# Self-attention: masking queries by two one-input operations on GpSimd, and ScalarE's scale from a register

## What was changed

The mask of a pair of heads was one two-input operation on 128 x 2 x 128 elements, with `head_of16` broadcast along the columns. It becomes two operations on 128 x 128 elements with one input, a per-partition scalar from `head_of` and a constant 1.0; the semaphore is raised after the second. ScalarE loads the scale once into a register ahead of the loop, and the scaled maximum and the exponential of every step take it from there instead of from the 128 x 1 column `sim_scale`; the bias of the exponential stays a column.

```diff
             def sa_mask(t, pair):
 
-                h, half = 2 * pair, 2 * pair // HH
-                g.tensor_tensor(QM[:, h:h + 2, :], QT1[:, half, t * P:(t + 1) * P].unsqueeze(1).broadcast_to((P, 2, P)),
-                                head_of16[:, h % HH:h % HH + 2].unsqueeze(2).broadcast_to((P, 2, P)), ALU.mult).then_inc(signal("sa_qm"), 1)
+                for h in (2 * pair, 2 * pair + 1):
+                    mm = g.tensor_scalar(QM[:, h, :], QT1[:, h // HH, t * P:(t + 1) * P], head_of[:, h % HH:h % HH + 1], 1.0, ALU.mult, ALU.mult)
+                mm.then_inc(signal("sa_qm"), 1)
...
             act_chunks(qkv_chunk)
+            act.wait_ge(signal("keep_r"), 1)
+            sim_reg = act.alloc_register("sim_scale_bits")
+            act.reg_load(sim_reg, sim_scale[0:1, 0:1].bitcast(I32))
+
             def sa_exponentials(k):
...
-                s.activation(nms[:, i:i + 1], nmx[:, i:i + 1], ACT.Copy, scale=sim_scale[:, 0:1]).then_inc(signal("sa_nms"), 1)
+                s.activation(nms[:, i:i + 1], nmx[:, i:i + 1], ACT.Copy, scale=sim_reg).then_inc(signal("sa_nms"), 1)
...
                 s.activation(EX[:, i, :], sa_bank[k % SAS].rearrange("p a n -> p (a n)"), ACT.Exp,
-                             bias=nms[:, i:i + 1], scale=sim_scale[:, 0:1], accum_out=rsum[:, i:i + 1]).then_inc(signal("sa_exp"), 1)
+                             bias=nms[:, i:i + 1], scale=sim_reg, accum_out=rsum[:, i:i + 1]).then_inc(signal("sa_exp"), 1)
```

## The program it belongs to

```python
h1 = _ln(x, ln1_g, ln1_b)
x = _attn(h1, h1, a1_wq, a1_wk, a1_wv, a1_wo, a1_bo, d_q1, d_k1, d_v1, d_w1) + x
...
def _attn(x, ctx, wq, wk, wv, wo, bo, dq, dk, dv, dw):
    q = (x @ wq).reshape(b, n, H, DH).transpose(0, 2, 1, 3)
    ...
    sim = jnp.einsum('bhid,bhjd->bhij', _fq(q, dq, 128.0, 8), _fq(k, dk, 128.0, 8)) * SCALE
    attn = jax.nn.softmax(sim, axis=-1)
    out = jnp.einsum('bhij,bhjd->bhid', _fq(attn, dw, 0.0, 8), _fq(v, dv, 128.0, 8))
    out = out.transpose(0, 2, 1, 3).reshape(b, n, D)
    return out @ wo + bo
```

## Where the time went without the edit

| | |
|---|---|
| time, median of 3 (range) | 1344.92 us (1344.31 to 1346.18) |
| profiled execution: its time, its span | 1345.41 us, 1343.7 us |
| busy in 700 to 850 us: PE, VectorE, ScalarE, GpSimd | 104.29, 147.58, 129.20, 120.22 us of 150 |
| row maximum, VectorE L1427 | 256 times, about 1208 ns each |
| exponential, ScalarE L1089 | 256 times, 1205 ns each |
| scaled maximum, ScalarE L1085 | 256 times, 294 ns each |
| rounding, GpSimd L518 | 256 times, 1122 to 1130 ns each |
| mask of two heads, GpSimd L508 | 128 times, 681 ns each |

### One profiled run, no edit

How to read it: one execution, slowest core, us unless ns; L and a number is a source line. 1 busy time by engine, 2 the same in 40 slices (tenths; PEclk the granted TensorE clock), 3 DMA queues, 4 the chain that set the end, 5 groups by cost and what they waited for, 6 DMA issues and landing times.

```text
span 1343.7 us, 19798 instructions
## 1 busy us (share of the span) xinstructions
PE 1037.3 (77%) x6991; PEld 586.9 (44%) x6991; DVE 967.5 (72%) x1719; ACT 754.0 (56%) x1384; POOL 617.8 (46%) x566
## 2 busy tenths in 40 slices
PE   5788888888899996676766667766754566699998
PEld 3566655565566652222222222222222344355565
DVE  2768999998222246999999999999984898522211
ACT  2556666655411246888888888888872444312110
POOL 2344453554200004887888787887862544400000
PEclk7889999999999997555566655566555777799999
DMA  7700001100000001666766666767670000000000
GB/s 198 175 5 1 1 22 64 48 1 1 1 0 0 29 34 32 148 141 136 142 141 142 137 141 139 142 142 138 142 148 5 1 1 1 0 0 16 16 16 16
DMA packets 308300, 89.50 MB, mean 67 GB/s; under 512 B 292395, under 2 KB 306669, under 8 KB 307949
## 3 DMA queue, kind: packets, MB, share of 16 engines
q1 hardware_dynamic: 308205, 88.28, 30.0%
HBM read 16.31 MB, written 4.83 MB: 16 GB/s over the span
## 4 chain that ended last, share of the span: by engine, by line
PE 31%; POOL 30%; issue 20%; DVE 12%; POOLq 3%; ACT 3%; DMA 1%; SPq 1%; DVEq 0%; ACTq 0%
POOL E L518 10%; PE MP L763 8%; PE SP L883 8%; POOL xn L518 5%; POOL XT L518 5%; PE SP L784 4%; POOL ET L508 4%; DVE mx L1211 3%; DVE sm L1228 3%; POOLq L443 2%; PE SP L812 2%; DVE X L1255 2%; PE MP L698 2%; PE MP L623 1%; DVE X L1250 1%
## 5 line engine op out<-in xcount | busy, mean ns | idle before, releaser
L1427 DVE TENSOR_REDUCE nmx<-SP 128x1 f32<-128x1024 f32 x171 | 206.4, 1208 | 6.8 <-PE SP L834 6.6
L1089 ACT ACTIVATE hT<-SP,nms,sim_scale 128x1024 f32<-128x1024 f32 x171 | 206.0, 1205 | 5.7
L834 PE MATMUL SP<-kq,ET 128*128 128x512 bf16 x342 | 163.1, 577 | 12.0 <-ACT hT L1089 8.5
L518 POOL TENSOR_SCALAR E<-hT,rfac 128x1024 f16<-128x1024 f32 x128 | 143.6, 1122 | 48.0 <-DVE rfac L1439 42.4
L999 ACT ACTIVATE ET<-TP 128x512 f32<-128x512 f32 (+3 forms) x192 | 95.4, 525 | 102.4 <-PE TP L665 101.6
L441 POOL TENSOR_TENSOR E<-E,rec 128x1232 f32<-128x1232 f32 x32 | 72.7, 2272 | 124.6 <-DVE rec L1233 87.6
L1211 DVE TENSOR_REDUCE mx<-SP 128x16 f32<-128x1232 f32 x64 | 91.3, 1427 | 44.2 <-PE SP L646 32.5
L441 POOL TENSOR_TENSOR hT<-hT,rec 128x1232 f32<-128x1232 f32 x32 | 73.2, 2287 | 88.5 <-DVE rec L1233 64.0
L508 POOL TENSOR_TENSOR ET<-kq,head_of 128x256 bf16<-128x256 bf16 x128 | 86.8, 681 | 57.9 <-DVE V L1420 48.3
L883 PE MATMUL SP<-XT,big 128*128 128x512 f32 x256 | 110.6, 593 | 1.5 <-ACT XT L953 1.5
L1085 ACT ACTIVATE nms<-nmx,sim_scale 128x1 f32<-128x1 f32 x256 | 75.3, 294 | 57.9 <-DVE nmx L1427 55.1
(11 more groups left out here) (226 smaller groups left out, 2286.9 us busy)
## 6 DMA issues: line engine op xcount, KB each, us to landing
X<-in_x SPq DMA_DIRECT2D x4, 512.0 KB, 6.8
big<-in_L_xattn_W SPq DMA_DIRECT2D x2, 1024.0 KB, 9.1
scratch<-AT SPq DMA_DIRECT2D x4, 512.0 KB, 2.7
A<-scratch SPq DMA_DIRECT2D x2, 1024.0 KB, 5.4
big<-in_L_xattn_ff_w SPq DMA_DIRECT2D x1, 2048.0 KB, 7.6
out<-X SPq DMA_DIRECT2D x4, 512.0 KB, 2.9
w_L_xattn_ff_w<-in_L_xattn_ff_w SPq DMA_DIRECT2D x1, 1024.0 KB, 7.8
AT<-E SPq DMA_TRANSPOSE x64, 2.7
```

The lines of the kernel that those rows point to most:

```text
L518: g.tensor_scalar(RN[k % SAR], EX[:, k % SAB, :], rfac[:, k % SAB:k % SAB + 1], HROUND, ALU.mult, ALU.add).then_inc(signal("sa_rn"), 1)
L834: mm = pe.matmul(sa_bank[k % SAS][:, c, :], QM[:, h, :], KT1[:, h // HH, at:at + 512], start=True, stop=True)
L1089: s.activation(EX[:, i, :], sa_bank[k % SAS].rearrange("p a n -> p (a n)"), ACT.Exp, bias=nms[:, i:i + 1], scale=sim_scale[:, 0:1], accum_ ...
L1427: v.tensor_reduce(nmx[:, k % SAB:k % SAB + 1], sa_bank[k % SAS].rearrange("p a n -> p (a n)"), AX, ALU.max, negate=True).then_inc(signal(" ...
```

## On the chip

The kernel now needs 0.55% more time.

The kernel takes 1352.65 us (median of five, 1351.43 to 1354.35) against 1344.92 before: ratio 1.0055, 95% interval 1.0033 to 1.0078, so 7.7 us or about half a per cent slower. The profiled execution took 1351.77 us, 6.4 us more than the profiled execution before, with a span of 1350.0 us.

What follows compares the result with a forecast made beforehand. The prediction took GpSimd's mask to decide, in 120 pairs of heads of the first 15 tiles. It added 0.05 to 0.06 us a pair, 6 to 7 us, onto 1344.9, giving 1351 us, between 1332 and 1367.

Steps and rivals of the forecast that it cites:

- its correction: GpSimd's masks in self-attention: of 0.11 us more a pair, some might be absorbed, leaving 0.05 to 0.06 us.
- The pace: Self-attention: GpSimd's rounding and VectorE's clip hold each other; with the mask, a pair of heads takes about 3.6 us.
- the factor behind it: Self-attention, after VectorE's clip: a small factor for which GpSimd's next rounding waits, 0.49 us.
- The mask's time: GpSimd's mask: about 0.36 us for one one-input operation, some 0.69 for two, against 0.58 for the two-input one.
- The step that failed: GpSimd's masks: bf16 may cost less than f32, so 0.05 to 0.06 us a pair, 120 times, 6 to 7 us.
- off the path: ScalarE in self-attention: waits 0.34 us for VectorE's maximum once a pair; savings from a register become more wait.
- The other side: GpSimd's masks: 0.25 us each, pairs 0.08 to 0.1 us shorter, near 1334 us; faster by over 0.2%: chance 0.34.

## Review

### Why the prediction was right, and its correction for the wrong reason

The main cause of the 7.7 us is GpSimd's mask: two one-input operations on 128 columns take longer than one two-input operation on 256, and GpSimd's queue sets the pace of self-attention. With the masks changed alone the kernel took 1.0044 times the time before (1.0028 to 1.0060), the whole change 1.0055 (1.0033 to 1.0078); with the register alone 0.9988 (0.9973 to 1.0002). From the first rounding to the last, self-attention took 478.0 us before, 484.4 after the change, 484.8 with the masks alone and 477.2 with the register alone.

- **The pace.** The prediction held that GpSimd's rounding, VectorE's clip and the factor behind it hold each other, with the mask of every second head in the same queue, and that the mask beyond some 0.3 us is on the path. This was right: without one mask of two, a pair of heads went from 3.72 to 3.37 us, 0.35 us less, and the kernel to 1322.98 us. In the steady part every second clip starts well inside a rounding. It took 0.72 us before, 0.84 after the change and 0.48 without the second mask, against 0.41 undisturbed, and ended 0.27 to 0.29 us after the rounding each time: VectorE's clip waits for the end of GpSimd's operation. The Trainium skill's page "SBUF — State Buffer", section "SBUF: two separate sides", says that VectorE in certain modes and GpSimd share one pair of ports under an exclusive lock, held for a whole instruction; these ends agree with it.
- **The mask's time.** Interpolated from other GpSimd operations, a one-input mask was taken at 0.36 us and two, overlapped, at 0.69; undisturbed they took 0.35 and 0.70 (16 of them 5.61 us, where eight two-input masks took 4.61, 0.58 each). In the loop, beside VectorE's clip, it was 0.81 against 0.70. The prediction's 0.11 us for a pair was the difference of undisturbed times (0.69 - 0.58); measured, that difference is 0.12, and in the steady part a pair lost 0.11 us (3.72 against 3.61).
- **The step that failed.** The prediction then took only half of it, 0.05 to 0.06 us, since bf16 might cost less than the f32 of its rows. Bf16 gave nothing back: the mask took the 0.35 to 0.36 us interpolated from f32 rows, and the steady pair lost the full amount, which would make 0.88 us a tile for eight masks. About 0.55 us of that came back elsewhere, at the three heads where VectorE also makes a tile's residual and statistics. At the first, the next maximum waits for TensorE's scores, and a later rounding hides part of that wait (0.64 us before the next rounding instead of 0.88). At the next, VectorE's clip falls into the mask: with one operation it waited for all of it and took 0.75 us, with two it got in between and took 0.52. A tile became 0.33 us longer in the median, 15 tiles 5 us; the stage grew by 6.4 us, since some tiles lost more than the median. The forecast of 1351 us was close because the halving had the right size, by luck and not by its reason. The part given back is read from the timelines, and no run changes it alone; it is there with the masks changed alone (30.44 us a tile in both). Without the second mask both readings hold: the rounding that comes earlier waits longer at the first of these heads (1.35 us), and at the next the clip ends 0.27 us after the first mask, as it does with two.
- **ScalarE.** It was held to be off the path, its gain turned into waiting. Right: its two operations fell by 0.09 us each, and its wait for the maximum rose from 55.1 to 108.2 us; with the register alone it rose to 101.2 and a pair stayed at 3.61 us. A small gain, up to the 3.6 us of that run's interval, is not excluded.
- **The other side.** The rival in the prediction was a cheap one-input mask, 0.25 us, and a faster kernel near 1334 us. The 0.35 us measured undisturbed rules it out.

### What to carry to other kernels

On an engine that sets the pace, compare the whole replacement, both operations and the gap between them, with the one that it replaces, and take the durations from undisturbed rows and from rows beside the neighbour that contends. Multiply by the number of rounds only where every round is limited by the same thing: here three of sixteen heads had another limit, and both the loss of 13 us and the saving of 40 us that such a product gave came out smaller. An operation made cheaper on an engine that already waits for another in every round may buy only more waiting: here ScalarE's 46 us became 46 us of wait.

### What the runs showed of the hardware

- Putting ScalarE's scale in a register instead of a 128 x 1 column took 0.09 us off an operation, the same for one column (294 to 203 ns) and for 1024 (1205 to 1115 ns). The Trainium skill's page "ScalarE: Activation LUTs", section "What ACT_TABLE_LOAD costs", has about 93 ns for each such column operand beside an immediate; these runs agree in size for a column beside a register. Neither operation was run with an immediate scale, so it is not shown that a register costs no more than one.
- A VectorE clip that started well inside a GpSimd operation ended 0.27 to 0.29 us after it, whether it took 0.48, 0.52, 0.72, 0.75 or 0.84 us for that; beside no GpSimd operation it took 0.41.
- Two short GpSimd operations in a row leave room for a waiting clip to get in between: it ended 0.27 us after the first of two, in 0.52 us where behind one operation of 0.61 us it took 0.75, and the second GpSimd operation took 0.54 us instead of 0.37.
- On GpSimd, undisturbed and back to back, a one-input operation on 128 x 128 bf16 elements took 0.35 us and a two-input one on 128 x 256 took 0.58, so two halves cost more than the whole.
